# Moving the rotation weights to another DMA queue, shortening the prologue's chain and adding products of zeros in a transformer block followed by a rotation

## The chip, the cores and the metric

The kernel runs on one core of one Trainium2 chip. The metric is the device time of one execution in microseconds. The median of three runs of the kernel before is 359.6 us (359.46, 359.60 and 362.06).

## The reference

The input `x` is 8 batches of 256 tokens with 144 channels, and `cond` is one vector of 144 numbers per batch. Everything is float32. Two layers follow each other.

The first is a transformer block with modulation. `ada = silu(cond) @ W_ada + b_ada` gives per batch two shifts, two scales and two gates. Then

- `h = layernorm(x) * (1 + scale) + shift`; 16 heads of 9 channels of ordinary softmax attention; `x = x + gate * (attention @ W_proj + b_proj)`
- `h = layernorm(x) * (1 + scale') + shift'`; `x = x + gate' * (gelu(h @ W_fc1 + b_fc1) @ W_fc2 + b_fc2)`, with 576 hidden channels.

The second rotates the channels inside a 64-dimensional subspace. `U` is the Q factor of a fixed 144 by 64 matrix `P`. Per batch `v = silu(cond) @ W.T + b` (2,016 numbers) fills a skew-symmetric 64 by 64 matrix `A`; with `R = expm(A)` and `z = x @ U` the output is `x + (z @ R - z) @ U.T`.

## The kernel before

**Stages.** A prologue (0 to about 34 us) loads, makes the modulation, and takes batch 0 up to its queries, keys and values. Then come nine turns, `turn_a(t)` for t = -1 to 7, each of eight slots n. In turn t the slots hold the maxima of the scores of batch t + 1, the scores and exponentials of batch t, the weighted values of batches t and t - 1, and the products of queries, keys and values of a batch further on. After the turns the second half of the block (here called the MLP) runs for pairs of batches in 48 slots, and a tail applies the rotation. "The first stack" is the stack of batch 0, made in the prologue; turn 0 is the first that computes scores.

**The order is written out by hand**, engine by engine; semaphores tie the engines together. Every engine and every DMA queue works strictly in the order of its own code. SyncE (SP) and ScalarE (ACT) have one DMA queue each.

**Stacks.** Queries and keys are split into three bf16 parts (`split`, on VectorE for batch 0, on POOL after that). SP writes the parts to DRAM (`parts_out(b)`, L1334 and L1337) and reads them back stacked over the partitions (`stack(b)`, `stack_rows`, L252 and L256, 16 transfers a batch; for batch 0 ScalarE's queue issues some of them). Maxima of batch b (L462 on TensorE, L967 on VectorE) wait for all of its stack. The maxima become two rows more of the stack, the shift: `shift` transposes them (L470), copies them (L1188) and sends them to `qks` (`shift_rows`, L274). For batch 0 ScalarE's queue does that. Scores (L482) wait for it.

**The chain.** 133 dependent steps: 63 of an elimination that factors `P.T P` (`eliminate`, L290 on TensorE, L769 to L771 on VectorE), 6 that make the basis, and 64 that find the signs of the Q factor (`reflect`, L306; L800 to L806). They run one to a slot in the turns and the MLP; PROLOGUE_STEPS of them (9) run before the first turn, and those that are left run in the tail. The signs and the rotated basis (L940 to L956) wait for the last.

**Rotation weights.** `w_rot` is loaded into `wrT_a` in eight pieces of 128 partitions, 256 KB each (L1220), and into `wrT_b` (a view of the tile `late`, L1215; 17 partitions, 272 KB). ScalarE's queue issues `wrT_b` in slot 3 of turn -1 and one piece in each of eight slots from there. They are read in turn 1 (`entries`).

**Turn -1** holds, beside the maxima of batch 0 and the chain: slot 0 the transposes of batch 1 (L411, L422), slot 1 the product `qk2` of batch 1, slot 2 `qk01` (L284, L285), slot 3 its values and the transposes of batch 2, slot 4 the first shift, slots 5 and 6 the products of batch 2, slot 7 `modulation_columns(1)` (L284, L285). The evacuations stand in the same slots of ScalarE.

**POOL** normalises, splits the later batches and, in the prologue between `normalise(1)` and `last_parts(1)`, makes the bf16 stack of the MLP's weights (`weight_stack`, L1427 to L1431), which the MLP reads.

**Products of zeros.** Before anything has been loaded TensorE runs eight bf16 products of a tile of zeros, 128 by 128 by 512, into a PSUM bank that nobody reads (`without_reader(8)`, L606).

Of the kernel before, what the change touches and what calls it, by code (L numbers as in the profile page):

```python
# [12 lines left out]
def cond_seq_program(nc, x, cond_t, w_qkv, w_rests, w_proj, w_fc1, w_fc2, w_ada, p_mat, p_t, w_rot, out):  # L13
# [27 lines left out]
    PROLOGUE_STEPS = 9  # L41
# [6 lines left out]
    with ctx:  # L48
# [172 lines left out]
        def real(b):  # L221
            return 0 <= b < B
# [56 lines left out]
        def _(pe):  # L279
# [255 lines left out]
            def turn_a(t):  # L535
                for n in range(NS):
# [8 lines left out]
                    if t == -1:  # L545
                        if n == 0:
                            transpose_h(1, 6)
                        if n == 1:
                            pe.wait_ge(s("wstack_ready"), 4)
                            qk("qk2", (2,), 1, 6)  # L550
                        if n == 2:
                            qk("qk01", (0, 1), 1, 5)
                        if n == 3:
                            values(1, 7)
                        if n == 4:
                            shift(0, 0, 5)
                        if n == 7:
                            modulation_columns(1)
# [48 lines left out]

            pe.wait_ge(s("idle_ready"), 1)
# [8 lines left out]
            chain(range(0, 1))  # L617
            qk("qk2", (2,), 0, 7)
            qk("qk01", (0,), 0, 5, 0)
            chain(range(1, 2))  # L620
            qk("qk01", (1,), 0, 5, 1)
            conditioning(0)
            conditioning(1)
            chain(range(2, 3))
            chain(range(3, 4))
            modulation_rests()
            chain(range(4, 5))
            values(0, 7)
            chain(range(5, 9))
# [116 lines left out]
            for i in range(2, 4):  # L746
                chain(mlp_steps(PAIRS, i))
# [8 lines left out]
        def _(dve):  # L756
# [247 lines left out]
            def turn_a(t):  # L1004
                for n in range(NS):
                    if real(t + 1):
                        maximum(t + 1, n)
                    chain(chain_steps(t, n))
                    if n == 0 and real(t - 2):
                        gated("proj", t - 2, 0, res[:, :, :])  # L1010
                    if n == 1:
                        if real(t - 1):
                            by_token(t - 1, 0)
                        if t == EXPM:
                            generator()
                    if n == 2 and real(t - 1):
                        by_token(t - 1, 1)
                    if n == 3:
                        if t == -1:
                            shift(0, 0)  # L1020
                        if t == EXPM:
                            polynomial()
                    if n == 4 and real(t - 2):
                        mlp_statistics(t - 2)
                    if n == 5 and t == EXPM:
                        exponential_of_scaled()
                    if (t, n) in SQUARES:
                        squared(SQUARES[t, n])
                    if n == 7 and t == -1:
                        shift(0, 1)  # L1030
                        modulation_columns(1)
# [12 lines left out]
            chain(range(0, 1))  # L1044
# [5 lines left out]
            chain(range(1, 2))  # L1050
            rest_of("qk01", 0, 0, 2)
            split(0)
            batch_rows()
            chain(range(2, 3))
            dve.wait_ge(s("x2_loaded"), 16)
            statistics(range(4, 8), "mv_ready")
            chain(range(3, 4))
            dve.wait_ge(s("msr_filled"), 1)
            nc.vector.tensor_copy(msr[:, :, :, :].rearrange("p b i c -> p (b i c)"), ps[0][:, :]).then_inc(s("msr_ready"), 1)
            for k in range(2):  # L1060
                chain(range(4 + k, 5 + k))
                statistics(range(8 + 4 * k, 12 + 4 * k), "mv_ready")
            chain(range(6, 9))
# [20 lines left out]
            for i in range(4):  # L1084
                chain(mlp_steps(PAIRS, i))
# [11 lines left out]
        def _(act):  # L1097
# [104 lines left out]
            def turn_a(t):  # L1202
                for n in range(NS):
                    if real(t):
                        exp(t, n)
                    if t == -1:
                        if n == 0:
                            evac_hT(1)
                        if n == 1:
                            evac_qk("qk2", 1, 2, 1)  # L1210
                        if n == 2:
                            evac_qk("qk01", 1, 0, 2)
                        if n == 3:
                            evac_values(1)
                            act.dma_start(wrT_b.rearrange("p (c n) -> p c n", n=VC), w_rot.rearrange("(c p) n -> p c n", p=C + 1)[128:C + 1]).then_inc(s("wr_loaded"), 16)  # L1215
                        if n == 4:
                            shift(0, 0)
                    rows = NS * t + n + 5
                    if 0 <= rows < NV // VC:
                        act.dma_start(wrT_a[:, VC * rows:VC * rows + VC], w_rot[(C + 1) * rows:(C + 1) * rows + 128, :]).then_inc(s("wr_loaded"), 16)  # L1220
# [27 lines left out]
            stack_after(act, 0, 0)  # L1248
            act.wait_ge(s("part2_written"), 16)
            stack_rows(act, 0, 5, 0)  # L1250
            evac_values(0)
            ada_rows()
# [54 lines left out]
        def _(sp):  # L1307
# [60 lines left out]

            parts_out(0)
            stack(0)  # L1370
            for t in range(-1, B):
# [34 lines left out]
        def _(pool):  # L1406
# [148 lines left out]
            weight_stack()  # L1555
# [9 lines left out]
            for t in range(-1, B):  # L1565
# [11 lines left out]
                if real(t - 2):  # L1577
                    mlp_deviations(t - 2)
                if real(t + 3):
                    split(t + 3)  # L1580
# [75 lines left out]
```

## Time and profile before

| | |
|---|---|
| median of three runs | 359.6 us |
| the profiled execution | 358.91 us, its span 357.2 us |
| mean granted TensorE clock | 0.833 of full speed |
| TensorE (PE) busy | 285.4 us, 80% of the span |
| VectorE (DVE) busy | 228.2 us, 64% |
| ScalarE (ACT) busy | 134.1 us, 38% |
| GpSimd (POOL) busy | 123.9 us, 35% |
| first maxima | 33.83 us |
| first scores (turn 0) | 69.75 us |

Busy time is an average over stages with different limits; each stage is read by what its last wait waits for. The chain of waits follows the work back from the last instruction, at each step to what released it; "ACTq" and "SPq" are stretches in which an engine's sequencer stands in the issue of a DMA. In the table of windows a DMA share is the mean busy share of 16 DMA engines, so that 0.06 is one engine at work, and PEclk is the granted share of 2.4 GHz, 0.50 being 1.2 GHz.

### The profile page before, as it was taken

To read this page: it belongs to the slowest core of one execution; us is meant where nothing else is said; L and a number is where in the kernel's file an instruction comes from. 1 tells how busy PE (TensorE), PEld (TensorE's weight loads), DVE (VectorE), ACT (ScalarE), POOL (GpSimd) and SP (SyncE) were. 2 spreads that over 40 slices of the span, in tenths; PEclk is the share of its full clock that TensorE was granted. 3 is DMA by queue.
4 is the path that set the end of the run, shared out by engine and by line. 5 is a ranking of instruction groups with operands and counts; after the bars stand their busy time and mean duration, and the time that the engine had idled before them with its cause. 6 is when DMAs were issued, how large, how long until landed. Compare 5 with 4: busy or idle time off the path is not lost.

```text
span 357.2 us, 7271 instructions
## 1 busy us (share of the span) xinstructions
PE 285.4 (80%) x2614; PEld 174.2 (49%) x2614; DVE 228.2 (64%) x713; ACT 134.1 (38%) x239; POOL 123.9 (35%) x315
## 2 busy tenths in 40 slices
PE   8865947298998789899997789998868978877564
PEld 4323514054445365565654455655543655566353
DVE  3586744168777979989798777734523465545542
ACT  5101311156565555656465455644203232300100
POOL 7866162401507127262450724144353000000000
PEclk9555555569999999999999988999967999959655
DMA  7150037367642403325043000000000000000003
GB/s 218 59 132 18 18 104 148 110 164 145 165 121 67 100 3 76 81 52 101 20 89 50 2 2 2 3 3 2 0 2 0 0 3 0 0 2 1 0 0 134
DMA packets 18437, 19.60 MB, mean 55 GB/s; under 512 B 2971, under 2 KB 14941, under 8 KB 18401
## 3 DMA queue, kind: packets, MB, share of 16 engines
q1 hardware_dynamic: 16480, 15.78, 18.3%
q10 hardware_dynamic: 1921, 3.35, 3.4%
q8 instruction: 21, 0.34, 0.4%
q14 instruction: 15, 0.12, 0.1%
HBM read 14.06 MB, written 4.88 MB: 53 GB/s over the span
## 4 chain that ended last, share of the span: by engine, by line
PE 49%; DVE 30%; issue 6%; DMA 6%; POOL 3%; ACT 2%; ACTq 2%; DVEq 0%; SPq 0%; POOLq 0%
DVE nm L967 10%; PE m L670 7%; DMA qks<-nmT 6%; PE pst L284 5%; PE m L501 4%; PE m L306 4%; PE pst L394 3%; PE ps L652 3%; PE pst L285 2%; PE pst L652 2%; DVE gm L771 2%; PE ps L462 2%; PE m L290 2%; DVE gp L770 2%; DVE qst L806 2%
## 5 line engine op out<-in xcount | busy, mean ns | idle before, releaser
L967 DVE TENSOR_REDUCE nm<-ps 128x4 f32<-128x1024 f32 x64 | 78.0, 1219 | 33.2 <-PE ps L462 30.9
L1176 ACT ACTIVATE pex<-pst 128x1024 f32<-128x1024 f32 x64 | 65.5, 1024 | 55.6 <-PE pst L482 54.9
L800 DVE TENSOR_SCALAR pm<-m 64x1 f32<-64x1 f32 x64 | 13.6, 213 | 41.7 <-PE m L306 41.2
L462 PE MATMUL ps<-qks 54*128 54x256 bf16 x256 | 28.1, 301 | 13.2 <-DVE nm L967 7.9
L501 PE MATMUL m<-pex,ve 128*32 128x256 f32 x512 | 36.8, 408 | 0.0
L1504 POOL TENSOR_TENSOR xin<-xin,res 128x288 f32<-128x288 f32 x16 | 12.7, 792 | 61.6 <-DVE res L996 61.6
L306 PE MATMUL m<-qst,ident 64*64 64x64 f32 (+42 forms) x128 | 20.4, 239 | 16.4 <-DVE qst L806 16.2
L290 PE MATMUL m<-gm,ident 64*64 64x65 f32 x126 | 23.3, 272 | 8.5 <-DVE gm L771 7.3
L482 PE MATMUL pst<-qks 56*128 56x256 bf16 x256 | 26.0, 281 | 3.0 <-DMA qks<-nmT 2.5
L306 PEld LDWEIGHTS m<-qst,ident 64*64 64x64 f32 x128 | 13.1, 143 | 30.8 <-DVE qst L806 23.7
L1483 POOL TENSOR_TENSOR qkr<-qk,parts 96x768 f32<-96x768 f32 x7 | 11.5, 1639 | 47.8 <-ACT parts L1154 35.9
L290 PEld LDWEIGHTS m<-gm,ident 64*64 64x64 f32 x126 | 13.6, 152 | 28.0 <-DVE gm L771 19.7
L462 PEld LDWEIGHTS ps<-qks 54*128 54x128 bf16 x256 | 7.7, 97 | 32.2 <-DVE nm L967 16.7
L284 PE MATMUL pst<-hTa,wqkv_a 128*96 128x256 f32 x46 | 18.5, 497 | 6.0 <-ACT hTr L1141 4.3
L771 DVE SCALAR_TENSOR_TENSOR gm<-m,gp,gm 64x64 f32<-64x64 f32 x63 | 17.4, 277 | 2.2
L501 PEld LDWEIGHTS m<-pex,ve 128*32 128x32 f32 x512 | 13.9, 113 | 9.6 <-issue 2.8
L394 PE MATMUL pst<-ef 64*64 64x64 f32 x448 | 16.7, 221 | 2.1 <-ACT nmT L1188 1.7
L770 DVE TENSOR_SCALAR gp<-gm,gp,below 64x1 f32<-64x1 f32 x63 | 16.7, 265 | 2.3
L806 DVE SCALAR_TENSOR_TENSOR qst<-m,piv,qst 64x63 f32<-64x63 f32 (+62 forms) x63 | 15.3, 242 | 2.2
L394 PEld LDWEIGHTS pst<-ef 64*64 64x64 f32 x448 | 14.9, 134 | 2.9 <-issue 2.6
L482 PEld LDWEIGHTS pst<-qks 56*128 56x128 bf16 x256 | 12.1, 98 | 7.8 <-issue 3.5
L1454 POOL TENSOR_SCALAR hb<-xin,negmu,rstd 128x144 f32<-128x144 f32 x30 | 14.2, 480 | 0.6
(245 smaller groups left out, 547.8 us busy)
## 6 DMA issues: line engine op xcount, KB each, us to landing
qks<-scr_qk SPq DMA_DIRECT2D x62, 72.0 KB
scr_qk<-parts SPq DMA_DIRECT2D x24, 144.0 KB, 2.0
qks<-scr_qk SPq DMA_DIRECT2D x58, 36.0 KB
wrT_a<-in_w_rot_dram ACTq DMA_DIRECT2D x8, 256.0 KB
gates<-scr_ada SPq DMA_DIRECT2D x2, 576.0 KB, 7.0
out_dram<-xin SPq DMA_DIRECT2D x8, 144.0 KB, 2.0
xin<-in_x_dram SPq DMA_DIRECT2D x1, 864.0 KB, 10.0
qks<-nmT SPq DMA_DIRECT2D x28, 4.0 KB
```

Source lines behind the costliest of these rows:

```text
L284: mm(o, a, wa, start=True, stop=False)
L290: mm(m4[0:R, 0:R + 1], ident[0:R, k:k + 1].to_broadcast([R, R]), gm[:, k:k + R + 1], start=True, stop=True).then_inc(s("g_row"), 1)
L306: mm(m4[0:R, 0:R - k], ident[0:R, k:k + 1].to_broadcast([R, R]), qst[:, k:R], start=True, stop=True).then_inc(s("pivot_row"), 1)
L394: last = mm(m[half, at:at + R], ef[half, p, 1 - e, :], ef[half, p, e, :], start=True, stop=True)
L462: ins = mm(ps[e][:, L * i:L * i + L], qs[64 * e:64 * e + KS, b % 3, 2 * g + i, 128 * lt:128 * lt + 128], ks[64 * e:64 * e + KS, b % 3, 2 * ...
L482: last = mm(pst[0][:, 2 * e + i, :], ks[64 * e:64 * e + KS + 2, t % 3, 2 * g + i, 128 * mt:128 * mt + 128], qs[64 * e:64 * e + KS + 2, t % ...
L501: last = mm(m[32 * j:32 * j + 32, 0:L], columns[:, 32 * (4 * g + j) - 16 * second:][:, 0:32], pex[:, n % 4, 2 * e + i, :], start=(n % 4 == ...
L670: last = mm(m7[:, C * lt:C * lt + C], gT[b // 2 % 2][:, c, b % 2, 128 * lt:128 * lt + 128], wfc2[:, c + lt * (c == FC), :], start=(c == 0) ...
L770: then(nc.vector.tensor_scalar(gp[:, 1:2], gm[:, k:k + 1], gp[:, 0:1], below[:, k:k + 1], ALU.mult, ALU.mult))
L771: nc.vector.scalar_tensor_tensor(out=gm[:, k + 1:k + R + 1], in0=m4[0:R, 1:R + 1], scalar=gp[:, 1:2], in1=gm[:, k + 1:k + R + 1], op0=ALU. ...
L967: nc.vector.tensor_reduce(nm[:, lt, :, 2 * g:2 * g + 2], ps2[:, :, :].rearrange("p e (h l) -> p e h l", h=2), AX.X, ALU.max, negate=True). ...
L1176: nc.scalar.activation(pex[:, n % 4, :, :], pst[0][:, :, :], ACT.Exp, scale=ATT_SCALE).then_inc(s("exp_done"), 1)
```

## The change

- All nine transfers of rotation weights move from ScalarE's queue to SP's: four pieces before `parts_out(0)`, four pieces and `wrT_b` after `stack(0)`.
- PROLOGUE_STEPS goes from 9 to 6. The tail runs seven steps of the chain in place of four. The steps that stay in the prologue stand at other places in it: the first no longer stands ahead of `last_channels` on VectorE.
- The transposes of batch 1, their evacuation and `modulation_columns(1)` go from turn -1 into the prologue; `qk2`, `qk01` and the values of batch 1 come one slot earlier in turn -1.
- ScalarE's `ada_rows` stands earlier, behind a wait for `own_ready`.
- 17 products of zeros are added on TensorE in the prologue, in groups of 4, 4, 3, 3 and 3.
- POOL's `weight_stack` goes from the prologue into turn 0.

The core of the diff, with the moves in TensorE's and VectorE's prologue cut to one engine:

```diff
-    PROLOGUE_STEPS = 9
+    PROLOGUE_STEPS = 6
...
                     if t == -1:
                         if n == 0:
-                            transpose_h(1, 6)
-                        if n == 1:
                             pe.wait_ge(s("wstack_ready"), 4)
                             qk("qk2", (2,), 1, 6)
+                        if n == 1:
+                            qk("qk01", (0, 1), 1, 5)
                         if n == 2:
-                            qk("qk01", (0, 1), 1, 5)
-                        if n == 3:
                             values(1, 7)
                         if n == 4:
                             shift(0, 0, 5)
-                        if n == 7:
-                            modulation_columns(1)
...
+            def without_reader_in_maxima(n):
+
+                for _ in range(n):
+                    mm(ps[1][:, :], idle[:, 0:128], idle[:, :], start=True, stop=True)
...
             transpose_h(0, 6)
-            chain(range(0, 1))
+            without_reader(4)
             qk("qk2", (2,), 0, 7)
             qk("qk01", (0,), 0, 5, 0)
-            chain(range(1, 2))
+            chain(range(0, 1))
             qk("qk01", (1,), 0, 5, 1)
             conditioning(0)
             conditioning(1)
+            chain(range(1, 2))
+            modulation_columns(1)
+            without_reader_in_maxima(4)
+            modulation_rests()
             chain(range(2, 3))
+            values(0, 7)
             chain(range(3, 4))
-            modulation_rests()
+            transpose_h(1, 6)
+            without_reader_in_maxima(3)
             chain(range(4, 5))
-            values(0, 7)
-            chain(range(5, 9))
+            without_reader_in_maxima(3)
+            chain(range(5, 6))
+            without_reader_in_maxima(3)
...
-            for i in range(2, 4):
+            for i in range(2, 7):
                 chain(mlp_steps(PAIRS, i))
...
                             evac_values(1)
-                            act.dma_start(wrT_b.rearrange(...), w_rot.rearrange(...)[128:C + 1]).then_inc(s("wr_loaded"), 16)
...
-                    rows = NS * t + n + 5
-                    if 0 <= rows < NV // VC:
-                        act.dma_start(wrT_a[:, VC * rows:VC * rows + VC], w_rot[(C + 1) * rows:(C + 1) * rows + 128, :]).then_inc(s("wr_loaded"), 16)
...
             stack_after(act, 0, 0)
+            act.wait_ge(s("own_ready"), 4)
+            ada_rows()
             act.wait_ge(s("part2_written"), 16)
             stack_rows(act, 0, 5, 0)
             evac_values(0)
-            ada_rows()
+            evac_hT(1)
...
+            def rotation_weights(pieces):
+                for i in pieces:
+                    sp.dma_start(wrT_a[:, VC * i:VC * i + VC], w_rot[(C + 1) * i:(C + 1) * i + 128, :]).then_inc(s("wr_loaded"), 16)
+
+            rotation_weights(range(0, 4))
             parts_out(0)
             stack(0)
+            rotation_weights(range(4, NV // VC))
+            sp.dma_start(wrT_b.rearrange("p (c n) -> p c n", n=VC), w_rot.rearrange("(c p) n -> p c n", p=C + 1)[128:C + 1]).then_inc(s("wr_loaded"), 16)
...
             normalise(1)
-            weight_stack()
             pool.wait_ge(s("msr_ready"), 1)
...
                     mlp_deviations(t - 2)
+                if t == 0:
+                    weight_stack()
                 if real(t + 3):
                     split(t + 3)
```

## Rows read from the trace of the kernel before

**Rows 1.** Page, part 4: shares of the chain that ended last, by line.
```profile
DVE nm L967 10%; PE m L670 7%; DMA qks<-nmT 6%; PE pst L284 5%; PE m L501 4%; PE m L306 4%; PE pst L394 3%; PE ps L652 3%; PE pst L285 2%; PE pst L652 2%; DVE gm L771 2%; PE ps L462 2%; PE m L290 2%; DVE gp L770 2%; DVE qst L806 2%
```

**Rows 2.** The chain, 44 to 71 us: start us, us, what.
```profile
44.99 0.25 ACTq L1215
...
45.27 6.05 ACTq L1220
...
52.55 0.77 ACTq L274
...
53.36 16.25 DMA qks<-nmT
...
69.75 0.63 PE pst L482 x4
```

**Rows 3.** Windows: stretch, us, busy of five engines, granted clock, DMA share, GB/s.
```profile
0.00:9.00 9.00, 7.16 (x34) 3.76 (x34) 3.50 (x16) 4.70 (x4) 6.34 (x36) 1.00 0.72 219
9.00:18.00 9.00, 8.04 (x26) 3.04 (x30) 5.40 (x15) 0.95 (x2) 7.73 (x18) 0.51 0.18 56
34.00:42.00 8.00, 7.54 (x33) 3.83 (x31) 6.20 (x15) 1.55 (x5) 0.00 (x0) 0.50 0.01 2
...
65.00:66.00 1.00, 0.00 (x0) 0.00 (x0) 0.00 (x0) 0.00 (x0) 0.77 (x4) 0.50 0.06 23
```

**Rows 4.** Timeline of PE: start, us, instruction, [idle before and its releaser].
```profile
1.24 3.60 PE L606 MATMUL m<-idle 128*128 128x512 bf16 x8 [1.24 <-DVE idle L1033]
...
9.96 1.14 PE L284 MATMUL m<-hTa,wqkv_a 128*96 128x256 f32 x2 [1.48 <-issue]
...
33.83 0.61 PE L462 MATMUL ps<-qks 54*128 54x256 bf16 x4
...
36.09 0.61 PE L462 MATMUL ps<-qks 54*128 54x256 bf16 x4
...
66.92 0.61 PE L462 MATMUL ps<-qks 54*128 54x256 bf16 x4 [5.05 <-DMA qks<-scr_qk]
```

**Rows 5.** Timeline of DVE: the end of the first chain step.
```profile
9.01 0.28 DVE L771 SCALAR_TENSOR_TENSOR gm<-m,gp,gm 64x64 f32<-64x64 f32 x1
```

**Rows 6.** Timeline of SP's queue: parts 0, the end of stack 0, stack 4.
```profile
17.63 0.36 SPq L1334 DMA_DIRECT2D scr_qk<-parts  x1
...
24.49 0.64 SPq L256 DMA_DIRECT2D qks<-scr_qk  x2
...
115.99 0.72 SPq L256 DMA_DIRECT2D qks<-scr_qk  x2
...
121.07 0.68 SPq L252 DMA_DIRECT2D qks<-scr_qk  x2
```

**Rows 7.** DMA issues: queue, count, KB each, median us to landing.
```profile
scr_qk<-parts SPq DMA_DIRECT2D x24, 144.0 KB, 2.0
...
late<-in_w_rot_dram ACTq DMA_DIRECT2D x1, 272.0 KB
```

**Rows 8.** Timeline of POOL: weight stack (first, last), splits of batches 1 and 3.
```profile
14.72 0.69 POOL L1427 CAST whigh<-wrest 99x576 bf16<-99x576 f32 x1
...
22.38 1.40 POOL L1431 TENSOR_TENSOR wstack<-wsum,wrest 99x576 bf16<-99x576 f32 x1
...
45.70 1.63 POOL L1491 TENSOR_TENSOR parts<-qkr,parts 96x768 bf16<-96x768 f32 x1
...
87.61 1.64 POOL L1483 TENSOR_TENSOR qkr<-qk,parts 96x768 f32<-96x768 f32 x1 [7.81 <-ACT parts L1154]
```

**Rows 9.** Timeline of PE in the tail: the last two chain steps.
```profile
336.79 0.37 PE L306 MATMUL m<-qst,ident 64*64 64x2 f32 x2
...
338.22 0.37 PE L306 MATMUL m<-qst,ident 64*64 64x1 f32 x2 [1.05 <-DVE qst L806]
```

More of the change, by code:

```diff
@@ L1030, in turn_a @@
                         shift(0, 1)
-                        modulation_columns(1)
             nc.vector.memset(idle[:, :], 0.0).then_inc(s("idle_ready"), 1)
@@ L1043, in _ @@
             modulation_columns(0)
-            chain(range(0, 1))
             last_channels()
@@ L1049, in _ @@
             stack_of_weights()
-            chain(range(1, 2))
+            chain(range(0, 1))
             rest_of("qk01", 0, 0, 2)
@@ L1053, in _ @@
             batch_rows()
+            chain(range(1, 2))
+            modulation_columns(1)
+            dve.wait_ge(s("msr_filled"), 1)
+            nc.vector.tensor_copy(msr[:, :, :, :].rearrange("p b i c -> p (b i c)"), ps[0][:, :]).then_inc(s("msr_ready"), 1)
             chain(range(2, 3))
             dve.wait_ge(s("x2_loaded"), 16)
[L1056 to L1063, printed above, removed]
+            for k in range(3):
+                statistics(range(4 + 4 * k, 8 + 4 * k), "mv_ready")
+                chain(range(3 + k, 4 + k))
             dve.wait_ge(s("pt_loaded"), 16)
@@ L1083, in _ @@
                     chain(mlp_steps(u, i))
-            for i in range(4):
+            for i in range(7):
                 chain(mlp_steps(PAIRS, i))
@@ L1207, in turn_a @@
                         if n == 0:
-                            evac_hT(1)
+                            evac_qk("qk2", 1, 2, 1)
                         if n == 1:
-                            evac_qk("qk2", 1, 2, 1)
+                            evac_qk("qk01", 1, 0, 2)
                         if n == 2:
-                            evac_qk("qk01", 1, 0, 2)
-                        if n == 3:
                             evac_values(1)
-                            act.dma_start(wrT_b.rearrange("p (c n) -> p c n", n=VC), w_rot.rearrange("(c p) n -> p c n", p=C + 1)[128:C + 1]).then_inc(s("wr_loaded"), 16)
                         if n == 4:
                             shift(0, 0)
-                    rows = NS * t + n + 5
-                    if 0 <= rows < NV // VC:
-                        act.dma_start(wrT_a[:, VC * rows:VC * rows + VC], w_rot[(C + 1) * rows:(C + 1) * rows + 128, :]).then_inc(s("wr_loaded"), 16)
                     if n == 0 and real(t - 1):
```

## The prediction

> **What bounds the kernel now.** I began with the chain that ended last. Its line of shares [rows 1] names mostly VectorE's maxima and TensorE, as one expects of a stack in which every slot holds one maximum, one score product and one step of the elimination chain. One entry is foreign: 6% of the span is a transfer of `qks<-nmT`, which moves only 4 KB at a time. The same chain cut to 44 to 71 us [rows 2] shows where: at 44.99 ScalarE's queue issues `wrT_b` (`late`, 272 KB), the next issue of rotation weights (L1220) holds the queue for 6.05 us, the rows of the first shift follow at 52.55, and then the chain waits 16.25 us for them to land. The first scores of batch 0 (turn 0) start at 69.75. ScalarE itself is idle in this stretch; it cannot evacuate because it stands in a DMA issue. TensorE tells the same from its side [rows 4]: the first maxima of batch 1 come at 66.92 after 5.05 us of waiting for their stack.
>
> Then I asked what the transfers were doing. The window table [rows 3] has a DMA share of 0.06 at 65 to 66 us, which is one of sixteen engines, at 23 GB/s, just before the stack lands. A long wait with a nearly idle DMA system means that one engine has a backlog, and all that has a piece on it waits. I read `wrT_b` (17 partitions, [rows 7]) as that backlog.
>
> The same table gives the clock: 1.00 up to 9 us, then about half (1.2 GHz); at 34 to 42 us it is still 0.50 although PE is busy 7.54 of 8 us.
>
> **The change, part by part.**
>
> *Weights onto SP's queue.* Nine issues leave ScalarE: `wrT_b`, four pieces of 256 KB in turn -1 and four in turn 0. ScalarE's 6.05 us go, and so do the 16.25 us of the shift rows, since nothing stands in front of them on that queue. On SP they are moved past two things. The first four pieces (1.05 MB) stand in front of `parts_out(0)`, issued at 17.63 [rows 6]; 9 to 18 us moved only 56 GB/s against 219 before [rows 3], and at 219 they take 4.8 us. I cost them at nothing; if that cover is gone, what remains is the slack between the stack's landing (about 28.5) and the first maxima (33.83 [rows 4]), some 5 us. The other four and `wrT_b` stand in front of `parts_out(1)` and `stack(1)`, and this is where the stall goes: the stack of batch 1 is late next.
>
> Its time: the last issue of stack 0 ends at 24.49 + 0.64 = 25.1 [rows 6] and a landing takes 2.0 [rows 7] or more; I start the backlog at 28.5. One engine gets all of `wrT_b` and a sixteenth of four pieces: 272 + 64 = 336 KB (344 kB in thousands). At 23 GB/s [rows 3] that is 15.0 us: free at 43.5. Lower bound of the rate: `wrT_b` was issued at 44.99 and the rows behind it had landed at 53.36 + 16.25 = 69.61 [rows 2], so 278,528 B in 24.6 us, 11.3 GB/s, with other transfers on the engine. I take 23, because that row has nothing else in it.
>
> *The order in turn -1.* Let T be the first maxima (33.83 now). The split of batch 1 ends at 45.70 + 1.63 = 47.33 [rows 8], T + 13.5. Its products move up one slot, 36.09 - 33.83 = 2.3 us [rows 4], so T + 11.2.
>
> *The prologue.* Three chain steps go: a bare one takes 1.43 us [rows 9], 4.3 in all. The first step no longer stands in front of `last_channels`: VectorE is in that step until 9.29 [rows 5], and TensorE sits idle 1.48 us before 9.96 [rows 4]; about 0.9 us. In come the columns of the modulation, the transposes of batch 1 and 17 products of zeros. Eight took 3.60 us [rows 4], 0.45 each at the low clock, so 7.6 us, of which the four before 9.96 fill an idle stretch and the others partly lie under VectorE's statistics. At the low clock the two sides cancel: T = 33.8. If the zeros keep the clock at 1.00, all of it halves and T is about 28. I take 32, nearer to the low clock because of the row at 34 to 42 us. T hardly decides: with T = 32 the split ends at 43.2, about when the backlog does.
>
> *The sum for turn 0.* Stack 1 can be issued from 44.2, when its first part is written and the third issued. Sixteen issues take 115.99 to 121.07 + 0.68, 5.8 us [rows 6], and the last must land: at least 7.8 us; at most the 19.6 from 47.33 to 66.92 now [rows 4, 8]. I take 9, near the lower end, since the backlog is over by then. Landed at 53.2; with the maxima's products (0.61 [rows 4]) the first scores at about 53.9. TensorE reaches that slot at T + 20 = 52, by eight slots of 2.3 [rows 4] and somewhat more for the two with most products, so the stack still ends last. **Gain: 69.75 - 53.9 = 15.9 us.**
>
> *The new wait on ScalarE* (`own_ready`) has the last rows of stack 0 and two evacuations behind it; it is released by `batch_rows`, right behind the split whose third part those rows wait for anyway: nothing.
>
> *`weight_stack` in turn 0.* Six instructions on POOL, from 14.72 to 22.38 + 1.40 = 23.8: 9.1 us [rows 8]. In turn 0 POOL idles 7.81 us before the split of batch 3 [rows 8]. The stack fills that and pushes the split, and the shift of batch 1 behind it, by 1.3. Bounds 0 (something else holds that shift) and 9.1 (cover gone); I take **+1.3**.
>
> *Three chain steps at the end.* They run with nothing beside them: 338.22 - 336.79 = 1.43 each [rows 9]. **+4.3.** No cover: the signs and the rotated basis wait for the last step. BASIS_TURN goes from 5 to 6; POOL then finds its input earlier: nothing.
>
> Sum: -15.9 + 1.3 + 4.3 = -10.3. The profiled execution took 358.91 (span 357.2), so 348.6; it lies 0.7 under the median of 359.6, so **349.3**.
>
> **The rivals.**
>
> *The clock holds.* The zeros bridge the gaps, T = 28, stack 0 leaves about 2.5 us earlier, the backlog ends at 41, stack 1 takes its least, 7.8: 41.7 + 7.8 + 0.6 = 50.1, gain 19.6, sum -14.0: 345.6. For it: the clock was up at 8 us and fell after an idle stretch [rows 3, 4], which now holds four products. Against: 34 to 42 us [rows 3], dense and slow. The Trainium skill (TensorE: Matmul & The Clock Gate, Part 1) says that sustained activity releases the throttle; by it this rival would be the forecast, and the row of 34 to 42 us does not agree if busy share is activity.
>
> *The backlog drains more slowly.* The engine also carries pieces of the parts and of stack 1. At 18 GB/s it takes 19.1 us and ends at 47.6; with 10 for the stack the scores start at 48.3 + 10 + 0.6 = 58.9, gain 10.8, sum -5.2: 354.4. The Trainium skill (DMA: Bandwidth & Descriptors, Why a DMA increments its semaphore by 16 and not by 1) says that a transfer uses as many engines as the largest number up to 16 that divides its slowest dimension, the lowest-numbered first; by it the 17 rows of `wrT_b` lie on one engine that every part and every stack row of SP's queue also uses. The share of 0.06 agrees; no row here numbers the engines.
>
> *Slower: the queue blocks.* At the lower bound of 11.3 GB/s the backlog takes 30.4 us and ends at 58.9; stack 1 then lands at 68.6, scores at 69.2. Only 0.5 is gained against 5.6 of costs: +5.1, 364.7. It decides from a backlog that ends after 53.8 (13.6 GB/s). Against: in those 24.6 us the engine had weights and batch 1's stack as well.
>
> *The zeros do nothing.* T = 33.8, the split ends at 45.0, scores at 55.0: 350.4. That lies inside the forecast.
>
> **How the numbers follow.** Forecast (347 to 352.5): 0.65. Clock holds (344 to 347): 0.13. Slower drain (352.5 to 358): 0.17. Queue blocks (above 358): 0.05. 345 to 355 leaves out the 0.05, about 0.08 of the slower drain and 0.05 below. A measurement here can tell about 1%, 3.6 us, from no change: under 356.0 counts as faster, 0.65 + 0.13 + 0.10 = 0.88; same 0.07; slower 0.05.
>
> **What would show it.** In the trace after: no rotation weights on ScalarE's queue and no wait of many microseconds for `qks<-nmT` near turn 0; the first scores at 51 to 57 us, released by the stack of batch 1; a stretch before it with a DMA share near 0.06; POOL's split of batch 3 directly behind `weight_stack`; seven bare steps of 1.4 us at the end. I am wrong if turn 0 starts after 60, if the later turns grow by more than 2 us in sum, or if the clock is up through the first stack.

## The result, and the profile after

The kernel after takes 347.78 us (median of four executions, 345.25 to 350.58) against 359.53 for the kernel before (median of four, 358.87 to 362.06): a ratio of 0.964, with a 95% interval of 0.952 to 0.975. 349.3 was forecast. Ratios leave disturbed executions out, here and in the experiments, so that one can differ from the quotient of two medians, by 2% in one of them. The profiled execution took 345.29 us, span 343.5; it is one of the two short ones of its four, 2.5 under the median, which matters below when spans are subtracted.

The end of turn -1 first. This is the chain of waits of the kernel after (start us, us, what), where [rows 2] had `ACTq` and 16.25 us of `qks<-nmT`:

```profile
34.50 5.66 issue
40.19 1.64 POOL qkr L1491
...
42.80 1.64 POOL parts L1499
44.46 0.30 SPq L1338
...
44.80 0.39 SPq L256
...
50.26 0.32 SPq L252
50.62 3.98 DMA qks<-scr_qk
...
54.64 0.49 PE ps L462 x4
```

ScalarE's queue is gone from this stretch. What ends last is the stack of batch 1: its split on POOL until 44.44, sixteen issues by SP from 44.80, a landing. TensorE confirms it (timeline of PE, kernel after; start, us, instruction, idle before and its releaser):

```profile
33.66 0.47 PE L290 MATMUL m<-gm,ident 64*64 64x65 f32 x2
...
34.94 0.39 PE L462 MATMUL ps<-qks 54*128 54x256 bf16 x4
35.26 0.33 PE L290 MATMUL m<-gm,ident 64*64 64x65 f32 x2
...
54.64 0.47 PE L462 MATMUL ps<-qks 54*128 54x256 bf16 x4 [2.46 <-DMA qks<-scr_qk]
54.90 0.64 PE L482 MATMUL pst<-qks 56*128 56x256 bf16 x4
```

The first scores start at 54.90 in place of 69.75 [rows 4]. The wait for the stack is 2.46 us in place of 5.05, and TensorE's waits from 34 to 56 us have no row for the shift any more.

The windows (stretch, us, busy of five engines with counts, granted clock, DMA share, GB/s) show the backlog and the clock:

```profile
9.00:18.00 9.00, 9.00 (x24) 3.58 (x26) 4.39 (x13) 1.06 (x3) 4.08 (x15) 1.00 0.58 171
...
26.00:34.30 8.30, 8.30 (x27) 4.38 (x28) 6.36 (x32) 1.25 (x3) 6.04 (x21) 1.00 0.64 173
34.30:44.60 10.30, 7.40 (x52) 3.80 (x50) 9.39 (x26) 2.96 (x7) 4.37 (x5) 1.00 0.17 48
...
32.00:33.00 1.00, 1.00 (x4) 0.43 (x5) 0.57 (x4) 0.00 (x0) 0.84 (x4) 1.00 0.06 25
...
42.00:43.00 1.00, 0.55 (x7) 0.18 (x5) 0.94 (x3) 0.74 (x2) 0.92 (x2) 1.00 0.06 18
```

From 32 to 40 us one engine of sixteen is at work, at 25 to 26 GB/s: `wrT_b`, whose landing is told at 42.88. From 40 to 42 the first part of batch 1 goes out beside it, and the 18 GB/s are of the stretch in which it ends. The clock column has to be read with the durations beside it. The trace's first record of the clock comes at 34.34, and before that the column holds 1.00. A product of the chain (L290) takes 0.47 us at 33.66 and 0.33 at 35.26; so TensorE ran at 1.2 GHz up to there, nearly without a gap since 9 us (9.00 busy of 9.00, 8.30 of 8.30), and at 2.4 from 34.3 to 44.6. The same holds for the kernel before: its first record comes at 5.70, so the 1.00 of its first row in [rows 3] is full speed from 5.7 to 9.1 alone.

The tail of the kernel after, the same view as [rows 9]:

```profile
319.24 0.37 PE L306 MATMUL m<-qst,ident 64*64 64x5 f32 x2
320.68 0.37 PE L306 MATMUL m<-qst,ident 64*64 64x4 f32 x2 [1.06 <-DVE qst L814]
...
324.97 0.37 PE L306 MATMUL m<-qst,ident 64*64 64x1 f32 x2 [1.06 <-DVE qst L814]
```

Bare steps, 1.43 us apart. By stage, from the profiled executions ("first scores" is here the start of ScalarE's first exponential, 0.6 to 0.7 behind TensorE's row; "turns 2 to 6" run to the first exponential of batch 7):

| us | before | after | difference |
|---|---|---|---|
| first maxima on VectorE | 34.8 | 35.5 | +0.7 |
| from there to the first scores | 35.6 | 20.1 | -15.5 |
| turns 0 and 1 | 40.6 | 41.5 | +0.9 |
| turns 2 to 6 | 109.3 | 104.2 | -5.1 |
| turn 7, MLP, tail | 136.8 | 142.2 | +5.4 |
| span | 357.2 | 343.5 | -13.7 |

Two rows of this are not as forecast: turns 2 to 6, where nothing was expected, and "turn 7, MLP, tail", where 4.3 were.

### The profile page after: what moved, and what is told of

Read it like the earlier page. It is cut to its first block, busy times and chain, and to the rows that moved or that the text cites. A ratio compares the mean times of both kernels' runs of the same rounds, so it can differ in the third digit from the quotient of the medians.

```text
span 343.5 us, 7303 instructions
## 1 busy us (share of the span) xinstructions
PE 287.1 (84%) x2630; PEld 175.8 (51%) x2631; DVE 228.1 (66%) x713; ACT 134.3 (39%) x239; POOL 122.6 (36%) x315
## 4 chain that ended last, share of the span: by engine, by line
PE 52%; DVE 29%; issue 8%; POOL 4%; DMA 3%; SPq 2%; ACT 1%; DVEq 0%; POOLq 0%; ACTq 0%
DVE nm L975 10%; PE m L678 8%; PE m L306 5%; PE pst L284 4%; PE m L501 4%; PE pst L394 3%; PE ps L660 3%; PE pst L285 3%; PE pst L660 2%; PE ps L462 2%; DVE gm L779 2%; DVE qst L814 2%; DVE gp L778 2%; PE m L290 2%; DVE piv L813 2%
## 5 line engine op out<-in xcount | busy, mean ns | idle before, releaser
L808 DVE TENSOR_SCALAR pm<-m 64x1 f32<-64x1 f32 x64 | 13.7, 214 | 44.4 <-PE m L306 43.9
L306 PE MATMUL m<-qst,ident 64*64 64x64 f32 (+42 forms) x128 | 20.6, 239 | 20.1 <-DVE qst L814 20.0
L462 PE MATMUL ps<-qks 54*128 54x256 bf16 x256 | 26.4, 285 | 11.3 <-DVE nm L975 8.7
L501 PE MATMUL m<-pex,ve 128*32 128x256 f32 x512 | 35.1, 393 | 0.0
L306 PEld LDWEIGHTS m<-qst,ident 64*64 64x64 f32 x128 | 13.3, 146 | 33.8 <-DVE qst L814 27.1
L290 PEld LDWEIGHTS m<-gm,ident 64*64 64x64 f32 x126 | 13.0, 144 | 21.8 <-DVE gm L779 12.1
L290 PE MATMUL m<-gm,ident 64*64 64x65 f32 x126 | 22.3, 261 | 1.9 <-DVE gm L779 0.9
L462 PEld LDWEIGHTS ps<-qks 54*128 54x128 bf16 x256 | 7.6, 95 | 29.5 <-DVE nm L975 18.8
L284 PE MATMUL pst<-hTa,wqkv_a 128*96 128x256 f32 x46 | 17.1, 464 | 0.0
L678 PE MATMUL m<-wfc,pex 128*128 128x144 f32 x80 | 15.8, 359 | 0.0
```

The source lines that it names most:

```text
L284: mm(o, a, wa, start=True, stop=False)
L290: mm(m4[0:R, 0:R + 1], ident[0:R, k:k + 1].to_broadcast([R, R]), gm[:, k:k + R + 1], start=True, stop=True).then_inc(s("g_row"), 1)
L306: mm(m4[0:R, 0:R - k], ident[0:R, k:k + 1].to_broadcast([R, R]), qst[:, k:R], start=True, stop=True).then_inc(s("pivot_row"), 1)
L462: ins = mm(ps[e][:, L * i:L * i + L], qs[64 * e:64 * e + KS, b % 3, 2 * g + i, 128 * lt:128 * lt + 128], ks[64 * e:64 * e + KS, b % 3, 2 * ...
L501: last = mm(m[32 * j:32 * j + 32, 0:L], columns[:, 32 * (4 * g + j) - 16 * second:][:, 0:32], pex[:, n % 4, 2 * e + i, :], start=(n % 4 == ...
L678: last = mm(m7[:, C * lt:C * lt + C], gT[b // 2 % 2][:, c, b % 2, 128 * lt:128 * lt + 128], wfc2[:, c + lt * (c == FC), :], start=(c == 0) ...
```

## The experiments

The kernel before took medians of 358.1 to 358.7 us beside these runs; each ratio is to the kernel before on the same chip.

### The weights' queue, from both sides

First the kernel before with the nine transfers alone moved:

```diff
+            rotation_weights(range(0, 4))
             parts_out(0)
             stack(0)
+            rotation_weights(range(4, NV // VC))
+            sp.dma_start(wrT_b..., w_rot...[128:C + 1]).then_inc(s("wr_loaded"), 16)
...
-                            act.dma_start(wrT_b..., w_rot...[128:C + 1]).then_inc(s("wr_loaded"), 16)
-                    rows = NS * t + n + 5
-                    if 0 <= rows < NV // VC:
-                        act.dma_start(wrT_a[:, VC * rows:VC * rows + VC], ...).then_inc(s("wr_loaded"), 16)
```

> The kernel before with one part of the change alone: the nine transfers of rotation weights on SP's queue (four pieces before parts 0, four and wrT_b behind stack 0). My theory is that the stall of turn 0 was theirs: no wait of many us for qks<-nmT is left; the split of batch 1 still ends at 47.3 (the old order of turn -1), so its stack is issued from 47.7 and lands 9.8 us later, as in the changed kernel; first scores at 58 in place of 69.75. Turn 6 and the tail stay as they were. 358.9 - 11.7 = 347 us. The rival, that the prologue with its zeros and its fewer steps carries the gain, expects the first scores after 65 and 355 or more.

346.92 us (345.36 to 349.04), ratio 0.967 (0.961 to 0.973). Its chain of waits:

```profile
47.02 1.65 POOL parts L1494
...
49.04 0.39 SPq L256
...
54.15 0.32 SPq L252
54.51 3.12 DMA qks<-scr_qk
...
57.67 0.63 PE ps L462 x4
```

The stack of batch 1 ends last here too, 3 us later than in the kernel after, and the first exponential starts at 58.8. This one edit takes 11 us off, and with its interval it can't be told from the whole change.

Then the reverse, the kernel after with the nine transfers back on ScalarE's queue (`wrT_b` again right behind the evacuation of the values of batch 1, which now stands one slot earlier):

```diff
-            rotation_weights(range(0, 4))
             parts_out(0)
             stack(0)
-            rotation_weights(range(4, NV // VC))
-            sp.dma_start(wrT_b..., ...)
...
+                            act.dma_start(wrT_b..., ...)
+                    rows = NS * t + n + 5
+                    if 0 <= rows < NV // VC:
+                        act.dma_start(wrT_a..., ...)
```

> The changed kernel with the rotation weights back on ScalarE's queue, in the slots of the kernel before. Theory: the stall comes back whole, since all the rest of the change does not touch it: first scores at 64 to 68 in place of 54.9, 355 to 359 us. Rival (the weights' place matters little, the shorter prologue and the earlier slots carry the gain): first scores before 58, 345 to 350.

Its chain of waits:

```profile
35.51 0.25 ACTq L1218
...
35.78 5.02 ACTq L1223
...
42.03 0.77 ACTq L274
...
42.84 16.57 DMA qks<-nmT
...
59.55 0.62 PE pst L482 x4
```

The two stalls are back with nearly their old sizes, 5.02 and 16.57 us for 6.05 and 16.25 [rows 2]. From the first maxima to the first scores it takes 30.3 us instead of 20.1. What I expected of the absolute place (64 to 68) was missed: the first scores started at 60.2, and in this execution the prologue was short. TensorE's first maxima came at 29.11, against 34.94 in the kernel after with the same prologue on TensorE. Its windows:

```profile
5.75:16.00 10.25, 9.80 (x66) 5.78 (x68) 7.71 (x21) 2.11 (x4) 7.51 (x25) 1.00 0.59 168
16.00:29.60 13.60, 13.17 (x38) 5.47 (x36) 9.45 (x46) 2.58 (x7) 6.24 (x21) 0.50 0.41 89
```

Here the clock was up from 5.75 to 16. The time was missed as well: 355 to 359 was expected, the four executions took 343.89, 347.91, 357.46 and 362.82, and the ratio, 0.964 (0.955 to 0.973), is that of the whole change. By its time alone this run does not show that the move is needed. The profiled execution is the shortest of the four. Against the profile of the kernel after it loses 10.2 us between the first maxima and the first scores, and it wins 5.6 ahead of that and 5.5 behind turn 6, where its clock was up for longer (from 5.75 to 16; a mean of 0.91 in the MLP against 0.86). So the stall is shown by the trace and its price in time by the first experiment; what the rest of the change is worth without the move stays open.

### Is wrT_b a backlog on one engine?

The kernel after, `wrT_b` in two transfers:

```diff
-            sp.dma_start(wrT_b..., w_rot...[128:C + 1])
+            for rows in (slice(128, C), slice(C, C + 1)):
+                sp.dma_start(wrT_b[rows.start - 128:rows.stop - 128, :]..., w_rot...[rows])
```

> The changed kernel with wrT_b sent as two transfers, 16 partitions and 1, in place of one of 17. In the changed kernel its last piece landed at 42.9, ten microseconds after all other weights (32.5). Theory: that is a backlog on one engine made by the 17 rows; split, all weights have landed by 34 and the first part of batch 1 lands 2.0 to 2.5 us after its issue in place of 3.1. The stack of batch 1 is bound by the split (its end 44.4) as much as by the backlog, so the first scores gain 0 to 1.5 us from the same first maxima: 344 to 347 us. Rival (the weights are late because SP's queue as a whole is late): the last weight still lands at 40 or later.

Its windows, where the kernel after has a share of 0.06 at 32 to 33 us and still at 42 to 43:

```profile
32.00:33.00 1.00, 1.00 (x9) 0.56 (x5) 0.67 (x1) 0.00 (x0) 0.00 (x0) 1.00 0.29 51
33.00:34.00 1.00, 0.55 (x6) 0.11 (x4) 0.93 (x4) 0.64 (x2) 0.00 (x0) 1.00 0.18 43
34.00:36.00 2.00, 1.71 (x13) 1.07 (x12) 1.90 (x5) 0.09 (x1) 0.00 (x0) 1.00 0.00 1
```

The last weights land at 34.88 instead of 42.88. So 17 rows went through one engine, and 16 rows do not. The Trainium skill (DMA: Bandwidth & Descriptors, Why a DMA increments its semaphore by 16 and not by 1) has the rule that the engine count is the largest number up to 16 that divides the slowest dimension of both sides; the trace agrees. The time does not move: 346.04 us (342.64 to 349.40), ratio 0.965 (0.957 to 0.974), and from first maxima to first scores 20.3 us as against 20.1. In the kernel after the backlog ends at 42.88 and the split of batch 1 at 44.44: the engine is clear before the stack needs it.

### The products of zeros

The kernel after without its 17 products:

```diff
-            without_reader(4)
...
-            without_reader_in_maxima(4)
...
-            without_reader_in_maxima(3)
...
```

> The changed kernel without its 17 products of zeros (the eight at the start stay). They took TensorE's time ahead of the first maxima, which came at 34.94, later than before, and the matmuls beside them ran at half speed. Theory: they buy nothing; the first maxima come 1 to 2 us earlier and the first scores as much, 344 us beside a run of 345.3. Rival (they keep the clock up in turn -1, where 34 to 44 us ran at full speed): turn -1 runs at half speed, scores 1 to 3 us later, 347 to 349.

346.15 us (345.37 to 349.67), ratio 0.967 (0.960 to 0.973): the zeros buy nothing that can be measured. Stage by stage they cost and give back, so that neither the theory nor the rival came out as it stood. The first maxima start on VectorE at 32.2 without them and at 35.5 with them, 3.3 later (on TensorE at 30.61 and 34.94). From there to the first scores it takes 22.6 us without and 20.1 with, 2.5 less; without them the clock rose at 37.1 instead of 34.3.

### weight_stack in turn 0

The kernel after with `weight_stack` back in the prologue:

```diff
             normalise(1)
+            weight_stack()
...
-                if t == 0:
-                    weight_stack()
```

> The changed kernel with weight_stack back in POOL's prologue. The prediction costed its move at +1.3 us in turn 0 and 1. Theory: turns 0 and 1 (41.5 us from the first scores to those of batch 2) take 40 to 41, the prologue stays as it is, 343 to 345 beside 345.3. Rival (it was hidden in turn 0 and is in the way in the prologue): first maxima 1 us or more later, turns 0 and 1 unchanged.

346.93 us (341.65 to 351.53), ratio 0.957 (0.949 to 0.965). Turns 0 and 1 take 41.6 us together, 41.5 in the kernel after. The timeline of POOL of the kernel after shows why the 8 us cost so little:

```profile
65.40 0.66 POOL L1435 CAST whigh<-wrest 99x576 bf16<-99x576 f32 x1
...
72.03 1.40 POOL L1439 TENSOR_TENSOR wstack<-wsum,wrest 99x576 bf16<-99x576 f32 x1
73.39 1.64 POOL L1491 TENSOR_TENSOR qkr<-qk,parts 96x768 f32<-96x768 f32 x1
```

and that of the experiment:

```profile
72.89 1.64 POOL L1491 TENSOR_TENSOR qkr<-qk,parts 96x768 f32<-96x768 f32 x1 [7.81 <-ACT parts L1159]
```

Without it POOL idles 7.81 us; with it the split stands directly behind `weight_stack`, 0.5 later in absolute time, of which 0.4 is there already at the first scores (55.6 and 55.2).

### Three chain steps from the prologue to the tail

The kernel after with nine steps before the first turn and four in the tail:

```diff
-    PROLOGUE_STEPS = 6
+    PROLOGUE_STEPS = 9
...
+            chain(range(6, 9))
...
-            for i in range(2, 7):
+            for i in range(2, 4):
...
```

> The changed kernel with nine chain steps in the prologue again (three more behind the sixth) and four in the tail. Prediction's terms: 4.3 us less in the tail, about as much more ahead of the first maxima. Theory after the comparison: beside that the place of basis_norms goes back to turn 5 and turn 6 takes 19 to 22 us again in place of 17.0: 347 to 350. Rival (steps are worth the same anywhere, turn 6 was chance): 345, turn 6 stays at 17.

350.25 us (345.19 to 352.18), ratio 0.970 (0.960 to 0.979). The first maxima start at 39.2 instead of 35.5, and the first exponential at 60.9 instead of 55.6. At the other end the windows of the MLP and the tail of this kernel:

```profile
226.70:332.60 105.90, 84.40 (x526) 57.63 (x526) 49.66 (x234) 25.45 (x63) 24.36 (x66) 0.88 0.00 1
332.60:350.40 17.80, 9.43 (x64) 7.59 (x64) 7.04 (x19) 0.00 (x0) 0.00 (x0) 0.50 0.20 67
```

and of the kernel after:

```profile
214.20:325.70 111.50, 86.48 (x532) 59.45 (x532) 52.19 (x246) 25.32 (x63) 24.37 (x66) 0.86 0.00 1
325.70:343.50 17.80, 9.43 (x64) 7.57 (x64) 7.04 (x19) 0.00 (x0) 0.00 (x0) 0.50 0.19 67
```

With six steps in place of nine the first maxima come 3.7 us earlier; of the 5.3 at the first scores, the 1.6 more come behind the maxima (21.8 us to the first scores with nine, 20.1 with six). The end of the chain pays 5.6. Of that 4.3 is three steps of 1.43; the rest goes with the clock, 0.86 against 0.88 in the mean. The longer time of the nine steps is not theirs alone: this execution (352.18) is the longest of its four, its turns 0 and 1 take 45.2 us in place of 41.5 with the clock low from 91.5 to 101.8, and turns 2 to 6 take 107.7 in place of 104.2, of which 2.3 are turn 6 (19.3), the subject of the next section.

### Turn 6

Turns 2 to 6 lost 5.1 us, nearly all in turn 6 (21.7 to 17.0). Here the kernel before had a wait that I had not followed. Its timeline of POOL:

```profile
197.55 0.55 POOL L1437 TENSOR_TENSOR qn<-qn,neghalf 64x1 f32<-64x1 f32 x1 [10.74 <-DVE qn L783]
...
201.67 0.20 POOL L1498 CAST nmb<-nm 128x16 bf16<-128x16 f32 x1
```

and of PE:

```profile
202.22 0.28 PE L470 MATMUL pst<-identb,nmb 128*16 128x128 bf16 x2 [1.91 <-POOL nmb L1499]
```

In turn 5 `basis_norms` (L1437) stands 10.74 us for a result of the chain. Behind it on POOL stand the deviations of the MLP and the second half of the shift of batch 6 (L1498), and TensorE, idle for 1.91 us, waits for that. In the kernel after BASIS_TURN is 6 and that shift stands ahead of `basis_norms`. To test it I moved `basis_norms` alone in the kernel before:

```diff
+                if t == BASIS_TURN + 1:
+                    basis_norms()
                 if real(t - 2):
                     mlp_deviations(t - 2)
...
-                if t == BASIS_TURN:
-                    basis_norms()
```

> The kernel before with POOL's basis_norms moved alone, from turn 5 (in front of mlp_deviations and of the shift of turn 6) to turn 6 behind that shift. In the kernel before POOL stands 10.7 us in that wait and the shift of turn 6 comes late; in the changed kernel, where the step moved by itself with PROLOGUE_STEPS, turn 6 takes 17.0 us in place of 21.7. Theory: that wait is what made turn 6 long, so turn 6 takes 17 to 19 us here and the time is 354 to 356. Rival (the clock fell at 204 us by chance and turn 6 has nothing to do with POOL): 359, turn 6 stays at 21 to 22.

Its timeline of POOL and of PE:

```profile
198.00 0.20 POOL L1498 CAST nmb<-nm 128x16 bf16<-128x16 f32 x1 [3.33 <-issue]
198.82 0.54 POOL L1437 TENSOR_TENSOR qn<-qn,neghalf 64x1 f32<-64x1 f32 x1 [0.32 <-DVE qn L783]
```

```profile
201.51 0.28 PE L470 MATMUL pst<-identb,nmb 128*16 128x128 bf16 x2
```

The wait of 10.74 becomes 0.32, TensorE no longer idles for the shift, and turn 6 takes 17.8 us instead of 21.7. The time is 356.54 us (355.04 to 358.74), ratio 0.994 with an interval of 0.988 to 1.0002: the mechanism is shown, a gain in time is likely and not shown. The 21.7 also hold something else. In the kernel with the weights alone moved, and in the one with nine steps, the wait is there in full (10.74 and 11.58 us) and turn 6 takes 19.3; the clock does not fall in it, whereas in the kernel before it was low from 203.7 to 207.1 and from 213.9 to 217.3. So about 1.5 to 2.3 is the wait (19.3 against 17.8 and 17.0), and 2.4 a low clock. Whether the wait brought the fall about stays open.

### Versions put together

The kernel after without zeros, `weight_stack` in the prologue, `wrT_b` as 16 and 1 rows:

> The changed kernel without its 17 products of zeros, with weight_stack back in the prologue and wrT_b sent as 16 + 1 partitions. If the terms add up as measured: first maxima at 32.2 as without the zeros, first scores 20 us later (no backlog, nothing else late), 52.5 in place of 55.6; 0.9 less in turns 0 and 1; all else as in the changed kernel: 340 to 342 us. Rival (the first maxima and the stack depend on the clock, which the zeros held): first scores after 54.5, 344 or more.

346.78 us (341.23 to 350.36), ratio 0.958 (0.949 to 0.967), not the 340 to 342 of the theory. The first scores came at 53.9, between theory and rival; the MLP then had the low clock for 46 us and took 114.4, which gave all of it back.

The last three ran beside each other, on a chip where before took 358.73 (355.23 to 361.52). The kernel before with the weights on SP, `wrT_b` as 16 and 1 rows and the moved `basis_norms`, prologue and tail untouched:

> The kernel before with three edits: the rotation weights on SP's queue, wrT_b loaded as 16 rows and 1 row, basis_norms one turn later and behind the shift of its turn; prologue of 9 chain steps, 4 in the tail, no zeros added. If the whole gain of the change is the weights' move (and turn 6), and the prologue's shortening only exchanges steps, this is below the kernel after: first maxima near 36, first scores at 56 to 58 (58.8 with the weights on SP and wrT_b in one piece), turn 6 17 to 18 us, MLP and tail about 105.7, end near 340 to 342, time 342 to 344. Rival (the shorter prologue with its zeros carries a part of the gain): not under 347.

347.60 us (345.47 to 349.11), ratio 0.972 (0.967 to 0.976). I expected 342 to 344 and it missed: the first scores came at 60.4, with the clock low until 68.3 (with the weights alone moved, at 58.8, it was up from 43.6 to 50.5), and turn 6 took 18.8 with one stretch at the low clock. The time is the rival's, not under 347; but the kernel after, with the shorter prologue, took 348.82 on the same chip (below), so no gain from that prologue is shown either.

The version put together above, with products of zeros between the last steps of the tail:

```diff
             for i in range(2, 7):
+                without_reader(2)
                 chain(mlp_steps(PAIRS, i))
+            without_reader(4)
```

> The kernel after without its 17 zeros, weight_stack back in the prologue, wrT_b as 16 rows and 1 row, and products of zeros between the last chain steps of the tail. If the tail's seven steps are long because TensorE's clock is low there, zeros raise it and the tail (17.8 us from the first op of the signs to the end) shrinks by 2 to 3 us: time near 343. If the steps are bound by the latency from engine to engine, nothing changes: 345 to 347.

347.90 us (344.46 to 350.48), ratio 0.971 (0.965 to 0.976). Its timeline of PE and its windows:

```profile
323.82 0.37 PE L306 MATMUL m<-qst,ident 64*64 64x4 f32 x2
324.12 1.04 PE L602 MATMUL m<-idle 128*128 128x512 bf16 x2
325.25 0.37 PE L306 MATMUL m<-qst,ident 64*64 64x3 f32 x2
```

```profile
322.00:329.00 7.00, 6.63 (x21) 2.24 (x21) 3.52 (x18) 0.00 (x0) 0.00 (x0) 0.50 0.00 0
329.00:340.00 11.00, 8.22 (x54) 5.89 (x52) 5.18 (x15) 0.00 (x0) 0.00 (x0) 0.50 0.08 27
```

TensorE is busy 6.63 of 7 us, the clock stays at 0.50 to the end, the steps stay 1.43 apart and the last stage at 17.8. The zeros fit into the gaps without delaying a step, and do nothing: the clock did not rise. What a rise would be worth can be read in the kernel after, where two steps with nothing between them stand in the high clock (starts at 312.49 and 313.83): 1.34 us a step in place of 1.43. So the level is worth 0.09 us of a step.

And the kernel after once more, unedited:

> The kernel after, unedited, beside the two others on one chip. First scores 54 to 56, turns 2 to 7 as before the change but for turn 6 at 17 us, MLP and tail 105 to 112 according to how long TensorE's clock is low in it; time 345 to 350. If the scatter comes from the clock, the executions' times differ by several us again.

348.82 us (346.98 to 351.31), ratio 0.975 (0.970 to 0.980). Its profiled execution (span 347.5) has the first scores at 54.8, turns 2 to 6 at 106.4, and this MLP:

```profile
215.40:329.70 114.30, 90.65 (x532) 62.30 (x532) 52.24 (x246) 25.44 (x63) 24.26 (x66) 0.80 0.00 1
```

Mean clock 0.80 instead of 0.86, and 114.3 us instead of 111.5 for the same instructions. The intervals of the three ratios of this chip overlap: neither of the two other versions can be told from the kernel after.

## Why the prediction was right, and where it was not

**The stall and its end: right.** The move of the weights alone gives 11 us of 12, and with the weights moved back the stall returns. The place of the new limit was right too: the stack of batch 1 is late next. Its size, by step: backlog free at 43.5 forecast, 42.88 measured; rate 23 GB/s forecast, 25 to 26 measured; split of batch 1 at 43.2 forecast, 44.44 measured; issue to landing 9 forecast, 9.8 measured (44.80 to 54.6); first scores 53.9 forecast, 54.90 measured. The gain of the stage was 14.85 instead of 15.9. That the backlog and the split end about together held as well, with the split behind by 1.6; so loading `wrT_b` as 16 rows and 1 did not pay. The four pieces ahead of `parts_out(0)` cost nothing, as forecast: with the weights alone moved TensorE's first maxima come at 35.15, and with `basis_norms` alone moved, where the pieces stay on ScalarE's queue, at 35.15 too. One count of the working was wrong and entered no sum: in the kernel before five pieces are issued in turn -1 and three in turn 0, not four and four.

**T: outside its bounds.** I had first maxima of 28 to 33.8 on TensorE and took 32; it was 34.94. What failed is the place from which T was counted. The upper bound is the 33.83 of an execution whose clock was up from 5.7 to 9.1. With the prologue of the kernel before at the low clock throughout (the experiment with `basis_norms`, timeline of PE) it is 35.15:

```profile
34.74 0.47 PE L290 MATMUL m<-gm,ident 64*64 64x65 f32 x2 [0.93 <-DVE gm L771]
35.15 0.61 PE L462 MATMUL ps<-qks 54*128 54x256 bf16 x4
```

Beside that the 34.94 of the kernel after, as slow up to 34.3, bears out "at the low clock the two sides cancel". The zeros (1.91, 1.49, 1.49, 1.46 and 0.94 us, 7.3 in sum, with 16 of the 17 in the trace) delay TensorE's first maxima by 4.3, so they had cover for some 3 us. T hardly counted, as forecast, though for a reason I did not have: the split ended T + 9.5, not T + 11.2, with the clock up from 34.3. Without the zeros, where it rose at 37.1, the split ended T + 12.1.

**The rival with the clock** came in half. The clock did rise behind a prologue without gaps, but only at 34.3, after it and not in it. The Trainium skill (TensorE: Matmul & The Clock Gate, Part 1) says that sustained activity releases the throttle. The kernel after agrees with that only in that its clock rose, after 25 us at the low level nearly without a gap; the tail with zeros, 6.63 of 7 us busy and 0.50 until the end, does not agree. My row against this rival, 34 to 42 us of the kernel before, dense and slow [rows 3], was sound evidence: in these rows the busy share does not tell the level. The same prologue on TensorE reached the first maxima at 31.80 in the experiment with 16 rows and 1, where the clock was up early, so executions near this rival do occur.

**`weight_stack`, +1.3: too much.** Turns 0 and 1 are the same with it (41.5) and without it (41.6). `weight_stack` fills the time that POOL idled, and the split behind it comes no later from the first scores than 0.1 us: the lower bound, 0. The 0.9 by which these turns are longer than in the kernel before thus has another cause, which the runs do not separate; the kernel with the weights alone moved has 41.2.

**The tail, +4.3: right in kind.** Seven steps came, the bare ones 1.43 apart. The last stages grew by 5.4 in the profiled execution, 1.1 more, and in the second one by 8.2 (145.0), with the clock low for longer. With the weights moved back, seven steps in the tail too, they took 136.7 at a mean clock of 0.91 in the MLP: the steps are shown, and their 4.3 us are less than the 8.3 by which these stages differ between executions with the same seven steps. What I did not draw from my own terms is that this cost equals what the shorter prologue brings: nine steps or six, the runs do not separate them.

**BASIS_TURN, nothing: wrong.** This is the step that failed in the chain of reasons. I looked at when POOL would find its input and not at what its wait held up: the shift of batch 6, 1.91 us of TensorE. With the moved `basis_norms` alone turn 6 loses 3.9, of which 1.5 is the wait and 2.4 the low clock of the kernel before.

So the forecast was near for two reasons, and one of them is luck. The large term was right to 1 us. For the profiled execution the working gave 348.6, and it took 345.29, which is a time of the rival with the clock: turn 6 (4.7 unforeseen, 2.4 of them the low clock that the profile of the kernel before had there) was only in part made up by a smaller gain at the first scores and longer last stages (1.05 and 1.1, some 2 together). The median, 347.78, is nearer to 349.3 because two of the four executions took 350. In the second profile of the kernel after less of the gain remains: 106.4 for turns 2 to 6 and a span of 347.5.

## What to carry to other kernels

When a chain shows a wait for a tiny transfer, look at what was issued before it on the same queue and at the DMA share during the wait: here 0.06 of sixteen engines was one engine with a backlog. What paid was to issue the large transfer where its landing is not ahead of anything urgent; to give its slowest dimension a size that splits ended the backlog too, and moved no time, with the split of batch 1 already the later of the two. Follow every wait of an engine to the work behind it in its order, also on an engine that is busy only a third of the time. Steps of one serial chain moved from the front to the end here only changed places: count both ends before calling it a gain. And before a stage's time is taken as a starting point, ask which clock that execution had in it.

## What the runs showed of the hardware

- The same prologue on TensorE took 29.1 us in one execution (weights back on ScalarE's queue) and 34.9 in another (the kernel after); the clock was up from 5.75 to 16 in the first and not until 34.3 in the second.
- The MLP with the six- or nine-step prologue took 105.6 to 115.5 us, in step with the mean granted clock of the stretch (with six steps 0.91 for 105.9, 0.86 for 111.5, 0.80 for 114.3 and, with zeros in the tail, 115.5; with nine, three steps fewer in the stretch, 0.88 for 105.6 to 105.9). Differences of 1% between versions of this kernel are of the size of that scatter.
- The column of the granted clock holds 1.00 until the trace's first record of the clock, in the kernel after for 34 us at 1.2 GHz. The duration of one repeated instruction (L290: 0.47 or 0.33 us) tells the level. The mean over a whole span counts that stretch as full speed.
